# Split f32r products against plain fp32 matmuls in a two-attention pipeline with an expert part

## The chip, the cores and the metric

One core of a Trainium2 chip runs the kernel. The metric is the device time of one execution in microseconds, the median of three runs.

## The reference

The input is 16 images of 16x16 positions with 128 channels, fp32: 256 tokens an image, 4096 in all.

```python
x = x + _L0_conv_ref(_gn(x), ...)      # group norm, 16 heads of 32, windows of 64 tokens, shifted by 4
t = _to_tokens(x)
t = t + _L1_attn_ref(_ln_t(t), ...)    # layer norm, 8 heads of 16, all 256 tokens of an image
t = t + _L1_ffn_ref(_ln_t(t), ...)     # layer norm, 8 experts, the best two of each token
```

The parts that the change touches are the projections of both attentions, `qkv = qkv_weights x`, and the second attention's scores, `dots = einsum('bhqd,bhkd->bhqk', q, k) * scale`, for 8 heads of 256 x 256 an image. All of it is fp32.

## The kernel before, in words

Every engine has a program of its own, written in order by hand, and the engines meet at semaphores. One software pipeline runs over the images: iteration i handles eight stages of eight different images (lags at L345, pipeline at L350). X normalises an image (GpSimd), G makes the first attention's queries, keys and values, A is the first attention, M its output product, the layer norm and the second attention's queries, keys and values, Bm is the second attention's scores and softmax, R its output product, L the router, K the slots of the experts (GpSimd, four indirect DMAs, L583). An iteration has eight steps n = 0 to 7, and at each step every stage with work there issues its piece. Stages A, M and Bm run together with G in the thirteen iterations that start between 74.8 and 518.2 us (the start of an iteration is read from its first second-attention score); R joins in the second of them, L in the third, K in the fourth. After the pipeline comes the expert part (39 tiles of 256 rows), which has no edited line.

An iteration's steps on TensorE, in the order of the code from L1189 on: the second attention's scores of head n (L1193, into pSB at even n, pSA at odd n), at even n the first attention's scores in column groups of 64 (L1211, into pSA), one chunk of G's projection (L1179), the transposes of the head two steps back (L1222), at even n the product with the values in column groups of 32 (L1238), the M products at n = 5 (k), 6 (q) and 7 (v), at odd n the first attention's product with the values in column groups of 64 (L1282), at even n its transposes (L1307), at n = 3 and 7 one of G's two value products.

A split product (L1150) takes fp32 operands apart into a high part (f32r) and the rest (f32r), and adds three single-pass matmuls. The parts of x are made by ScalarE (xnh, L718) and GpSimd (xnl, L571), those of the second layer-normed input t1 by ScalarE (t1h, L689) and VectorE (t1l, L1000), those of the weights once at the start (ScalarE L607, L609, L739; VectorE).

```python
pe.matmul(out_, wh, xh, start=True, stop=False)
pe.matmul(out_, wl, xh, start=False, stop=False)
return pe.matmul(out_, wh, xl, start=False, stop=True)
```

The second attention's keys are evicted by ScalarE (L650) as high parts and by VectorE (L944) as low parts into kst1, and eight DMAs of SP (L442) put each head's 16 rows into a block-diagonal buffer kbd1 with a plane for the high and one for the low part. The queries hold their high parts in the first 64 rows and, by VectorE (L918), low parts in the others. A head's scores are then, for each half of the queries, two f32r matmuls over all 128 rows, high plane and low plane (L1193).

GpSimd also scales the two softmaxes (L549, L557) and clears the buffers at the start (L500, L501, L516). ScalarE evicts G's values to v0 with four operations (L670) and the second attention's values v1 (L633) at step 0. SP's queue issues the constants (L383 to L406), then for each image the kbd0 DMAs of the first attention's keys (L418) and the others.

Of the kernel before, what the change touches and what calls it, by code (L numbers as in the profile page):

```python
# [7 lines left out]
TOK = 256  # L8
# [31 lines left out]
C0_DMAS, C1_DMAS, F_DMAS = 3 * 16, 8 * 16, 16  # L40
# [20 lines left out]
def chunk_use(n):  # L61

    return n + n // NCH
# [49 lines left out]
def hybrid_kernel(nc, x_tok, x_ch, w0, wo0, bo0, pos, mask, ident_d, gmat_d, sel_d, iota_d,  # L113
                  w1, bq1, bk1, bv1, wo1, bo1, rw, rb, f1, f1b, f2, f2b, out):
    f32, f32r, u32 = mybir.dt.float32, mybir.dt.float32r, mybir.dt.uint32
# [3 lines left out]
    with ctx:  # L119
# [73 lines left out]
        wvs = q0[:, 0, 0:2, :].rearrange("p a b -> p (a b)")  # L193
# [7 lines left out]
        w0h = sa_("w0h", [C, 2 * NCH * 128], f32r)  # L201
        w0l = sa_("w0l", [C, 2 * NCH * 128], f32r)
        wvh = sa_("wvh", [C, H0 * D0], f32r)
        wvl = sa_("wvl", [C, H0 * D0], f32r)
        w1h = sa_("w1h", [C, W1COLS], f32r)
        w1l = sa_("w1l", [C, W1COLS], f32r)
# [9 lines left out]
        xnh = sa_("xnh", [C, 2, TOK], f32r)  # L216
        xnl = sa_("xnl", [C, 2, TOK], f32r)
        kst0 = sa_("kst0", [128, NCH, TOK])
        o0 = sa_("o0", [128, NCH, TOK])
        w0s = o0[:, :, :].rearrange("p a b -> p (a b)")  # L220
        xt = sa_("xt", [128, 2, 2, C])
        t1 = sa_("t1", [128, 2, C])
        t1h = sa_("t1h", [C, TOK], f32r)
        t1l = sa_("t1l", [C, TOK], f32r)


        q1 = sa_("q1", [128, 2, 2, TOK], f32r)
        kst1 = sa_("kst1", [128, 2, 2, TOK], f32r)
        kbd1 = [sa_(f"kbd1_{p}", [128, 2, 2, 4, TOK], f32r) for p in range(2)]
# [51 lines left out]
        def bank(name):  # L281
# [12 lines left out]
        z_half, z_kv, z_k1 = sem("z_half"), sem2("z_kv"), sem("z_k1")  # L294
        c_w0h, c_w0l, c_wvh, c_wvl, c_w1s, c_w1h, c_w1l, c_bq, c_bias = (
            sem(n) for n in ("c_w0h", "c_w0l", "c_wvh", "c_wvl", "c_w1s", "c_w1h", "c_w1l", "c_bq", "c_bias"))
        gn_st, gn_ag, gn_sq, gn_e2, gn_mm, gn_cp, gn_q, gn_v, gn_eps, gn_pow = (
            sem(n) for n in ("gn_st", "gn_ag", "gn_sq", "gn_e2", "gn_mm", "gn_cp", "gn_q", "gn_v", "gn_eps", "gn_pow"))
        x_c, x_s, x_h, x_l = sem("x_c"), sem("x_s"), sem("x_h"), sem("x_l")
# [8 lines left out]
        k1_dma = [sem("k1_dma0"), sem("k1_dma1")]  # L308
        m_xb, m_o, m_t, m_st, m_ag, m_eps, m_pow, m_tn, m_T, m_hi, m_lo, m_k, m_khi, m_klo, m_q, m_qhi, m_qlo = (
            sem(n) for n in ("m_xb", "m_o", "m_t", "m_st", "m_ag", "m_eps", "m_pow", "m_tn", "m_T", "m_hi", "m_lo",  # L310
                             "m_k", "m_khi", "m_klo", "m_q", "m_qhi", "m_qlo"))
# [70 lines left out]
        def _(sp):  # L382
# [18 lines left out]
            sp.dma_start(bq1s[:, :], bq1).then_inc(d_c1, 16)  # L401
            sp.dma_start(bk1s[:, :], bk1).then_inc(d_c1, 16)
# [5 lines left out]
            def iteration(X, G, A, M, Bm, R, L, K):  # L408
# [72 lines left out]
        def _(pool):  # L481
            pool.memset(half[:, :], -0.5).then_inc(z_half, 1)
            pool.wait_ge(z_half, 1)
            pool.memset(kbd0[0][:, :, :, :], 0.0)
# [11 lines left out]
            def iteration(X, G, A, M, Bm, R, L, K):  # L496
# [18 lines left out]
                if X is not None and X.j in (2, 3):  # L515
                    pool.memset(kbd1[X.par][:, :, :, :, :].bitcast(f32), 0.0).then_inc(z_k1, 1)  # L516
                for n in range(8):
# [42 lines left out]
                    if X is not None and n == 0:  # L560

                        wait(pool, x_l, X.j)
# [4 lines left out]
                        pool.tensor_tensor(xns[:, :], xns[:, :], grs[:, X.cols(1)].to_broadcast([C, TOK]),  # L567
                                           ALU.mult).then_inc(x_s, 1)
# [33 lines left out]
        def _(a):  # L602
            a.dma_start(gmat, gmat_d).then_inc(d_gm, 16)
            a.dma_start(w0s, w0[:, 0:2 * H0 * D0]).then_inc(d_w0, 16)
            a.dma_start(wvs, w0v).then_inc(d_wv, 16)
            a.wait_ge(d_w0, 16)
            a.activation(w0h[:, :], w0s, ACT.Copy).then_inc(c_w0h, 1)  # L607
            a.wait_ge(d_wv, 16)
            a.activation(wvh[:, :], wvs, ACT.Copy).then_inc(c_wvh, 1)  # L609

            def iteration(X, G, A, M, Bm, R, L, K):
                def keys_or_queries(n):
# [8 lines left out]
                    else:  # L621
                        wait(a, sa_mm, (G.j - 1) * AU)
                        if G.j < 2:
                            a.wait_ge((c_wvl, c_w1l)[G.j], 1)
# [3 lines left out]
                for n in range(8):  # L628
# [14 lines left out]
                    if M is not None and n == 6:  # L643
# [3 lines left out]
                        wait(a, k1_dma[(M.par + 1) % 2],  # L647
                             (M.half + M.par) * 128 if M.j > 0 else 0)
                        for g in range(2):
                            last = a.activation(kst1[:, 0, g, :], pM[:, g * TOK:(g + 1) * TOK], ACT.Identity,  # L650
                                                bias=bk1s[:, g:g + 1])
                        last.then_inc(m_khi, 1)
# [22 lines left out]
                    if M is not None and n == 7:  # L675
# [8 lines left out]
                        last.then_inc(m_qhi, 1)  # L684
# [816 lines left out]
```

## Time and profile before

| | us |
|---|---|
| median of 3 runs (846.45, 847.60, 851.84) | 847.6 |
| the profiled execution | 848.34 |
| its span | 846.4 |
| TensorE busy | 685.5 (81%) |
| VectorE busy | 541.4 (64%) |
| ScalarE busy | 508.9 (60%) |
| GpSimd busy | 479.2 (57%) |
| mean granted clock | 0.931 of 2.4 GHz |

The profiled execution is one of its own, 0.7 us above the median. Its span is the time between its first and last instruction; 1.9 us lie around it. The attention part reaches to about 655 us, the expert part's tiles from 690 to 815, and the rest is the gathering of the output. A matmul in fp32 shows as two records of TensorE, in f32r as one. Times in the rows below are microseconds from the span's start; `[2.86 <-ACT v L670]` means that the engine was idle for 2.86 us ahead of the row and that the end of ScalarE's instruction at L670, which writes v, released it.

### The profile page before, as it was taken

How to read it: one execution, taken by the hardware profiler on the slowest of the kernel's cores; microseconds unless marked ns; L12 is line 12 of the kernel's file. 1: busy time of each engine (PE TensorE's matmuls, PEld its weight loads, DVE VectorE, ACT ScalarE, POOL GpSimd, SP SyncE). 2: the span in 40 equal slices, each digit the busy share in tenths (PEclk: the TensorE clock that was granted, in tenths of full speed). 3: DMA queues.
4: the chain of work that ended last, by engine and by line, in shares of the span. 5: the costliest groups of instructions: out<-in, count | busy, mean ns of one | idle time of the engine just before them, and what ended most of it. 6: DMA issues, size and time to landing. Idle time of an engine off the chain costs nothing. (4 is left out here: it accounts for less than half of the span.)

```text
span 846.4 us, 16815 instructions
## 1 busy us (share of the span) xinstructions
PE 685.5 (81%) x5302; PEld 528.7 (62%) x5302; DVE 541.4 (64%) x1593; ACT 508.9 (60%) x1427; POOL 479.2 (57%) x526
## 2 busy tenths in 40 slices
PE   2787999998989898989889898988776269999820
PEld 2466777776667676767667676766654148888720
DVE  5376767877677786858676777868543435556522
ACT  2556777676766766757666676756654136666510
POOL 8455455547475657556574746464555516666545
PEclk9899999999999999989998999989998579999975
DMA  7112312315132232405041322332172223333238
GB/s 220 34 27 32 58 32 32 101 16 126 45 83 71 57 92 36 118 9 124 21 110 44 83 81 47 96 88 45 58 201 108 92 49 89 89 89 86 73 103 227
DMA packets 63373, 67.45 MB, mean 80 GB/s; under 512 B 11346, under 2 KB 58578, under 8 KB 62770
## 3 DMA queue, kind: packets, MB, share of 16 engines
q1 hardware_dynamic: 54086, 54.05, 26.1%
q0 software_dynamic: 4544, 9.38, 3.3%
q10 hardware_dynamic: 4656, 2.95, 1.3%
q8 instruction: 44, 0.72, 0.4%
q14 instruction: 43, 0.35, 0.1%
HBM read 36.00 MB, written 28.64 MB: 76 GB/s over the span
## 5 line engine op out<-in xcount | busy, mean ns | idle before, releaser
L549 POOL TENSOR_TENSOR pb<-pb,rcb 128x512 f32<-128x512 f32 x128 | 155.5, 1215 | 220.9 <-DVE rcb L845 220.5
L594 POOL DMA_INDIRECT ysl<-yo,dst x78 | 74.6, 957 | 63.1 <-issue 36.0
L1222 PE MATMUL pTB<-ident,pb 128*128 128x128 f32 x512 | 82.1, 284 | 12.6 <-ACT ptb L725 9.3
L711 ACT ACTIVATE pb<-pSB,mxb 128x256 f32<-128x256 f32 x128 | 59.5, 469 | 52.2 <-DVE mxb L953 51.5
L725 ACT ACTIVATE ptb<-pTB 128x512 f32<-128x512 f32 x128 | 77.4, 605 | 15.1 <-PE pOB L1238 10.6
L731 ACT ACTIVATE pta<-pTA 128x512 f32<-128x512 f32 x64 | 38.3, 599 | 77.4 <-PE pTA L1307 77.3
L557 POOL TENSOR_TENSOR pa<-pa,rca 128x512 f32<-128x512 f32 x64 | 66.7, 1042 | 29.3 <-DVE rca L1016 29.3
L1222 PEld LDWEIGHTS pTB<-ident,pb 128*128 128x128 f32 x512 | 57.7, 143 | 36.4 <-issue 27.2
L1152 PE MATMUL pG<-xnh,w0h 128*128 128x256 f32 x120 | 42.0, 350 | 41.8 <-ACT v L670 36.1
L1238 PE MATMUL pOB<-ptb,v 128*32 128x256 f32 x512 | 74.3, 415 | 0.0
L1211 PE MATMUL pSA<-kbd,q 128*64 128x256 f32 x512 | 72.2, 404 | 2.4 <-ACT pb L711 1.7
L583 POOL DMA_INDIRECT slots<-rec,slot x64 | 63.1, 986 | 17.5 <-issue 16.8
L711 ACT ACTIVATE pb<-pSA,mxb 128x256 f32<-128x256 f32 x128 | 59.9, 480 | 19.5 <-DVE mxb L953 18.9
L953 DVE TENSOR_REDUCE mxb<-pSB 128x2 f32<-128x512 f32 x64 | 43.8, 684 | 32.6 <-remote 22.3
L953 DVE TENSOR_REDUCE mxb<-pSA 128x2 f32<-128x512 f32 x64 | 44.2, 691 | 26.8 <-PE pSA L1193 25.3
L1152 PEld LDWEIGHTS pG<-xnh,w0h 128*128 128x128 f32 x120 | 24.0, 200 | 50.6 <-issue 31.6
L969 DVE TENSOR_TENSOR pa<-pSA,bias 128x512 f32<-128x512 f32 x64 | 43.8, 685 | 16.8 <-PE pSA L1211 16.6
L1099 DVE COPY xs<-pG 128x256 f32<-128x256 f32 x39 | 16.6, 424 | 56.1 <-issue 27.5
L1193 PE MATMUL pSB<-kbd,q 128*128 128x256 f32 x256 | 45.7, 302 | 5.4 <-issue 3.7
L1282 PE MATMUL pOA<-pta,v 128*64 128x64 f32 x1024 | 44.8, 231 | 5.8 <-issue 3.3
L1006 DVE TENSOR_REDUCE sma<-pa 128x8 f32<-128x512 f32 x64 | 43.7, 683 | 8.6 <-ACT pa L701 7.9
L1193 PE MATMUL pSA<-kbd,q 128*128 128x256 f32 x256 | 48.4, 313 | 0.0
(213 smaller groups left out, 1909.8 us busy)
## 6 DMA issues: line engine op xcount, KB each, us to landing
slots<-sel_dram SPq DMA_DIRECT2D x16, 1040.0 KB
kbd<-kst SPq DMA_DIRECT2D x64, 128.0 KB, 2.6
kbd<-kst SPq DMA_DIRECT2D x128, 64.0 KB
xt<-slots SPq DMA_DIRECT2D x39, 130.0 KB
xch<-x_ch_dram SPq DMA_DIRECT2D x4, 512.0 KB, 6.7
xt<-x_tok_dram SPq DMA_DIRECT2D x16, 128.0 KB, 2.4
xch<-t SPq DMA_DIRECT2D x16, 128.0 KB, 3.9
fw<-f_dram SPq DMA_DIRECT2D x1, 2048.0 KB, 9.2
```

The lines of the kernel that those rows point to most:

```text
L549: pool.tensor_tensor(pb[:, b, :, :], pb[:, b, :, :], rcb[:, b, :].unsqueeze(2).to_broadcast([128, 2, TOK]), ALU.mult).then_inc(sb_nrm, 1)
L557: pool.tensor_tensor(pa[:, b, :, :], pa[:, b, :, :], rca[:, b, :].unsqueeze(2).to_broadcast([128, 8, WIN]), ALU.mult).then_inc(sa_nrm, 1)
L583: pool.indirect_dma_start(slots, bass.IndirectOffsetOnAxis(ap=slot[:, K.par, k, s:s + 1], axis=0), rec[:, K.par, s, k, :], None).then_inc( ...
L594: pool.indirect_dma_start(ysl, bass.IndirectOffsetOnAxis(ap=dst[:, t % YB, n:n + 1], axis=0), yo[:, t % YB, n, :], None).then_inc(y_dma[t ...
L711: last = a.activation(pb[:, b, qc, :], (pSB, pSA)[n % 2][:, qc * TOK:(qc + 1) * TOK], ACT.Exp, bias=mxb[:, b, qc:qc + 1], accum_out=smb[:, ...
L725: a.activation(ptb[:, k % 3, :, :], pTB[:, :].rearrange("p (a b) -> p a b", a=2), ACT.Copy).then_inc(tb_ev, 1)
L953: v.tensor_reduce(mxb[:, b1, :], bank[:, :].rearrange("p (a k) -> p a k", a=2), AX.X, ALU.max, negate=True).then_inc(sb_max, 1)
L1152: pe.matmul(out_, wh, xh, start=True, stop=False)
L1193: mm = pe.matmul((pSB, pSA)[n % 2][:, qc * TOK:(qc + 1) * TOK], q1[:, Bm.par, n // 4, qc * 128:(qc + 1) * 128], kbd1[Bm.par][:, part, n // ...
L1211: mm = pe.matmul(pSA[WIN * w:WIN * w + WIN, cc * TOK:(cc + 1) * TOK], q0[:, A.par, 2 * hf + cc, t:t + WIN], kbd0[A.par][:, 2 * hf + cc, :, ...
L1222: mm = pe.transpose(pTB[:, kc * TOK + qc * 128:kc * TOK + (qc + 1) * 128], pb[:, k % PBUFS, qc, kc * 128:(kc + 1) * 128], ident[:, :])
L1238: mm = pe.matmul(pOB[r:r + PAD1, g * TOK:(g + 1) * TOK], v1[:, J.par, kc, h * PAD1:(h + 1) * PAD1], ptb[:, h % 3, kc, :], start=(kc == 0), ...
```

## The change

All split products become one plain fp32 matmul each: 8 chunks of 256 columns and 2 of 512 of G, and M's four of 256 for k and q and two for v. The inputs are kept whole: xn instead of xnh and xnl, t1f instead of t1h and t1l, and the weights are loaded without a split (wqk0, wv0) or, for the second attention, copied by ScalarE into a layout with 32 columns a head, of which 16 are zero (wqk1, wv1). The second attention's keys and queries are evicted by ScalarE alone, 32 rows a head, to k1 and q1; a head's scores are two fp32 matmuls over these 32 rows. kbd1, its DMAs and its memsets go. At the start SP loads the biases bq1 and bk1 with eight DMAs (16 rows each) in place of two, and waits for GpSimd's zeros ahead of them.

```diff
-            def split_product(out_, wh, wl, xh, xl):
-                pe.matmul(out_, wh, xh, start=True, stop=False)
-                pe.matmul(out_, wl, xh, start=False, stop=False)
-                return pe.matmul(out_, wh, xl, start=False, stop=True)
...
-                        pe.wait_ge(x_l, G.j + 1)
+                        pe.wait_ge(x_s, G.j + 1)
...
-                    split_product(projection(G, chunk_use(n))[:, 0:TOK], w0h[:, c * 128:(c + 1) * 128], w0l[:, c * 128:(c + 1) * 128],
-                                  xnh[:, G.par, :], xnl[:, G.par, :]).then_inc(g_mm, 1)
+                    pe.matmul(projection(G, chunk_use(n))[:, 0:TOK], wqk0[:, c * 128:(c + 1) * 128], xn[:, G.par, :],
+                              start=True, stop=True).then_inc(g_mm, 1)
...
                         if n == 0:
-                            pe.wait_ge(m_qlo, Bm.j + 1)
-                            pe.wait_ge(k1_dma[Bm.par], Bm.half * 128 + 128)
+                            pe.wait_ge(m_qev, Bm.j + 1)
...
+                        r, g = PAD1 * (n % 4), n // 4
                         for qc in range(2):
-                            for part in range(2):
-                                mm = pe.matmul((pSB, pSA)[n % 2][:, qc * TOK:(qc + 1) * TOK],
-                                               q1[:, Bm.par, n // 4, qc * 128:(qc + 1) * 128],
-                                               kbd1[Bm.par][:, part, n // 4, n % 4, :],
-                                               start=(part == 0), stop=(part == 1))
+                            mm = pe.matmul((pSB, pSA)[n % 2][:, qc * TOK:(qc + 1) * TOK],
+                                           q1[r:r + PAD1, Bm.par, g, qc * 128:(qc + 1) * 128],
+                                           k1[r:r + PAD1, Bm.par, g, :], start=True, stop=True)
...
-                            pe.wait_ge(m_lo, M.j + 1)
+                            pe.wait_ge(m_tf, M.j + 1)
...
-                            mm = split_product(pM[:, g * TOK:(g + 1) * TOK], w1h[:, c:c + 128], w1l[:, c:c + 128],
-                                               t1h[:, :], t1l[:, :])
+                            mm = pe.matmul(pM[:, g * TOK:(g + 1) * TOK],
+                                           wqk1[:, 1 if n == 5 else 0, 4 * g:4 * g + 4, :, :].rearrange("p h t d -> p (h t d)"),
+                                           t1f[:, :], start=True, stop=True)
...
-                    if X is not None and n == 4:
-                        pool.wait_ge(x_h, X.j + 1)
-                        pool.tensor_tensor(xnl[:, X.par, :], xns[:, :], xnh[:, X.par, :].bitcast(f32),
-                                           ALU.subtract).then_inc(x_l, 1)
...
-                    if X is not None and n == 3:
-                        wait(a, g_mm, (X.j - 1) * GU)
-                        a.wait_ge(x_s, X.j + 1)
-                        a.activation(xnh[:, X.par, :], xns[:, :], ACT.Copy).then_inc(x_h, 1)
...
-                    if M is not None and n == 5:
-                        v.wait_ge(m_hi, M.j + 1)
-                        v.tensor_tensor(t1l[:, :], pM[:, 0:TOK], t1h[:, :].bitcast(f32),
-                                        ALU.subtract).then_inc(m_lo, 1)
...
-                if M is not None:
-                    wait(sp, m_klo, M.j + 1)
-                    if M.j < 2:
-                        sp.wait_ge(z_k1, M.j + 1)
-                    for h in range(8):
-                        rows = slice(D1 * h, D1 * h + D1)
-                        sp.dma_start(kbd1[M.par][rows, :, :, h % 4, :].bitcast(f32), kst1[rows, :, :, :].bitcast(f32))\
-                          .then_inc(k1_dma[M.par], 16)
...
-            sp.dma_start(bq1s[:, :], bq1).then_inc(d_c1, 16)
-            sp.dma_start(bk1s[:, :], bk1).then_inc(d_c1, 16)
+            sp.wait_ge(z_w1, 1)
+            for r in range(4):
+                rows, of_head = slice(PAD1 * r, PAD1 * r + D1), slice(D1 * r, D1 * r + D1)
+                sp.dma_start(bq1s[rows, :], bq1[of_head, :]).then_inc(d_c1, 16)
+                sp.dma_start(bk1s[rows, :], bk1[of_head, :]).then_inc(d_c1, 16)
```

TensorE's order before, the odd step 3 with the start of step 4, in an iteration with G, A, M and Bm (pTA and pTB take transposes, pSA and pSB scores, pG projections, pOA the first attention's output; kbd_1 is a block-diagonal key buffer, in the 64-row lines that of the first attention):

```order
L1307 MATMUL pTA<-ident,pa 128x128 x4
L1193 MATMUL pSA<-kbd_1,q 128x256 x4
L1152 MATMUL pG<-xnh,w0h 128x256
L1153 MATMUL pG<-xnh,w0l 128x256
L1154 MATMUL pG<-xnl,w0h 128x256
L1222 MATMUL pTB<-ident,pb 128x128 x4
L1282 MATMUL pOA<-pta,v 64x64 x8
L1152 MATMUL pG<-wvh,xnh 128x512
L1153 MATMUL pG<-wvh,xnl 128x512
L1154 MATMUL pG<-wvl,xnh 128x512
L1193 MATMUL pSB<-kbd_1,q 128x256 x4
L1211 MATMUL pSA<-kbd_1,q 64x256 x4
```

The same place after; the line numbers are those of the changed kernel:

```order
L1244 MATMUL pTA<-ident,pa 128x128 x4
L1131 MATMUL pSA<-k,q 128x256 x2
L1118 MATMUL pG<-xn,wqk 128x256
L1159 MATMUL pTB<-ident,pb 128x128 x4
L1219 MATMUL pOA<-pta,v 64x64 x8
L1273 MATMUL pG<-wv,xn 128x512
L1131 MATMUL pSB<-k,q 128x256 x2
L1148 MATMUL pSA<-kbd_1,q 64x256 x4
```

The four score passes are two matmuls over 32 rows, the three passes of a product are one. Nothing changes its place. The 32-row scores stand between transposes and a product over all 128 rows at odd steps, and ahead of a column group at the even step.

SP's queue at the start before (the last constants, then the kbd0 DMAs of the first image):

```order
L401 DMA bq1s<-bq_dram 128x2
L402 DMA bk1s<-bk_dram 128x2
L403 DMA bv1s<-bv_dram 128x2
L404 DMA rws<-rw_dram 128x8
L405 DMA rbs<-rb_dram 128x16
L406 DMA iota<-iota_dram 128x8
L418 DMA kbd_0<-kst 32x4x256 x4
```

And after, from the second pair of bias DMAs of four:

```order
L395 DMA bq1s<-bq_dram 16x2
L396 DMA bk1s<-bk_dram 16x2
L395 DMA bq1s<-bq_dram 16x2
L396 DMA bk1s<-bk_dram 16x2
L395 DMA bq1s<-bq_dram 16x2
L396 DMA bk1s<-bk_dram 16x2
L397 DMA bv1s<-bv_dram 128x2
L398 DMA rws<-rw_dram 128x8
L399 DMA rbs<-rb_dram 128x16
L400 DMA iota<-iota_dram 128x8
L412 DMA kbd_0<-kst 32x4x256 x4
```

Six more DMAs stand ahead of the first image's keys.

## Rows read from the trace of the kernel before

**Rows 1.** By window: length; busy (count) of PE, PEld, DVE, ACT, POOL; clock; DMA.
```profile
138.30:172.80 34.50, 32.50 (x290) 24.87 (x289) 26.55 (x71) 26.05 (x80) 18.59 (x19) 1.00 0.30 70
...
438.80:478.80 40.00, 35.87 (x293) 27.12 (x293) 28.02 (x79) 26.39 (x81) 23.28 (x27) 0.91 0.27 67
...
207.80:554.80 347.00, 310.26 (x2630) 234.81 (x2629) 255.30 (x713) 236.22 (x713) 207.58 (x232) 0.96 0.29 71
```

**Rows 2.** TensorE's waits from 210 to 550: total us, times, longest.
```profile
PE pG L1152 <- ACT v L670: 26.9, 17, 2.9
PE pM L1152 <- DVE t1l L1000: 3.1, 9, 0.5
PE pG L1152 <- ACT kst L620: 2.9, 9, 0.3
```

**Rows 3.** TensorE's timeline at step 0: start, duration, line, operands, count.
```profile
443.95 0.55 PE L1152 MATMUL pG<-xnh,w0h 128*128 128x256 f32 x1 [2.86 <-ACT v L670]
```

**Rows 4.** The same stretch on SP's queue, GpSimd and ScalarE.
```profile
431.49 5.11 SPq L442 DMA_DIRECT2D kbd<-kst  x8
...
439.47 0.96 POOL L583 DMA_INDIRECT slots<-rec,slot  x1 [0.30 <-issue]
...
441.51 0.60 ACT L633 ACTIVATE v<-pM 128x512 f32<-128x512 f32 x1 [2.22 <-remote]
```

**Rows 5.** Busy time in the window behind that wait (columns of Rows 1).
```profile
443.10:449.90 6.80, 5.95 (x26) 4.33 (x26) 2.54 (x6) 4.24 (x12) 3.46 (x6) 0.50 0.00 0
```

**Rows 6.** TensorE's timeline, an odd step with f32r products.
```profile
417.05 0.60 PE L1307 MATMUL pTA<-ident,pa 128*128 128x128 f32 x4
417.41 0.72 PE L1193 MATMUL pSA<-kbd,q 128*128 128x256 f32 x4
417.96 0.28 PE L1152 MATMUL pG<-xnh,w0h 128*128 128x256 f32 x1
418.08 0.28 PE L1153 MATMUL pG<-xnh,w0l 128*128 128x256 f32 x1
```

**Rows 7.** TensorE's timeline in the expert part, plain fp32 matmuls.
```profile
741.38 1.03 PE L1383 MATMUL pSA<-xs,ws 128*128 128x256 f32 x4
742.25 1.03 PE L1383 MATMUL pTA<-xs,ws 128*128 128x256 f32 x4
```

**Rows 8.** TensorE's timeline around a column group of step 6.
```profile
430.16 0.28 PE L1193 MATMUL pSB<-kbd,q 128*128 128x256 f32 x1
430.36 1.08 PE L1211 MATMUL pSA<-kbd,q 128*64 128x256 f32 x8
431.38 0.66 PE L1222 MATMUL pTB<-ident,pb 128*128 128x128 f32 x4
431.79 0.37 PE L1152 MATMUL pG<-xnh,w0h 128*128 128x256 f32 x1
431.99 0.28 PE L1153 MATMUL pG<-xnh,w0l 128*128 128x256 f32 x1
```

**Rows 9.** TensorE's waits, from 60 to 104 (first row) and from 560 to 640.
```profile
PE pSB L1193 <- DMA kbd<-kst: 1.6, 1, 1.6
...
PE pTB L1222 <- ACT ptb L725: 5.8, 6, 2.0
PE pSB L1193 <- issue: 2.6, 1, 2.6
PE pM L1152 <- DVE t1l L1000: 2.5, 2, 1.9
...
PE pM L1152 <- DVE q L918: 0.9, 1, 0.9
```

**Rows 10.** Timeline of the start: TensorE and SP's queue.
```profile
23.80 0.58 PE L1152 MATMUL pG<-xnh,w0h 128*128 128x256 f32 x1 [4.71 <-ACT v L670]
...
14.11 0.43 SPq L401 DMA_DIRECT2D bq1s<-bq_dram  x1
...
17.35 2.73 SPq L418 DMA_DIRECT2D kbd<-kst  x4
```

More of the change, by code:

```diff
@@ L215, in hybrid_kernel @@
         xns = sa_("xns", [C, TOK])
-        xnh = sa_("xnh", [C, 2, TOK], f32r)
-        xnl = sa_("xnl", [C, 2, TOK], f32r)
+        xn = sa_("xn", [C, 2, TOK])
         kst0 = sa_("kst0", [128, NCH, TOK])
         o0 = sa_("o0", [128, NCH, TOK])
-        w0s = o0[:, :, :].rearrange("p a b -> p (a b)")
         xt = sa_("xt", [128, 2, 2, C])
         t1 = sa_("t1", [128, 2, C])
[L223 to L229, printed above, removed]
+        t1f = sa_("t1f", [C, TOK])
+        q1 = sa_("q1", [128, 2, 2, TOK])
+        k1 = sa_("k1", [128, 2, 2, TOK])
         v1 = sa_("v1", [128, 2, 2, H1 * PAD1])
@@ L645, in iteration @@
                         a.wait_ge(m_k, M.j + 1)
-                        wait(a, k1_dma[(M.par + 1) % 2],
-                             (M.half + M.par) * 128 if M.j > 0 else 0)
+                        wait(a, sb_mm, (M.j - 1) * BU)
                         for g in range(2):
-                            last = a.activation(kst1[:, 0, g, :], pM[:, g * TOK:(g + 1) * TOK], ACT.Identity,
+                            last = a.activation(k1[:, M.par, g, :], pM[:, g * TOK:(g + 1) * TOK], ACT.Identity,
                                                 bias=bk1s[:, g:g + 1])
-                        last.then_inc(m_khi, 1)
+                        last.then_inc(m_kev, 1)
                     for J, u in collected(A, M, n):
@@ L913, in iteration @@
                         v.tensor_copy(slot[:, K.par, :, :], slotf[:, :, :]).then_inc(q_slot, 1)
-                    if M is not None and n == 7:
-                        v.wait_ge(m_qhi, M.j + 1)
-                        for g in range(2):
-                            last = v.scalar_tensor_tensor(q1[64:, M.par, g, :], pM[64:, g * TOK:(g + 1) * TOK],
-                                                          bq1x[64:, g:g + 1], q1[64:, M.par, g, :].bitcast(f32),
-                                                          ALU.add, ALU.subtract)
-                        last.then_inc(m_qlo, 1)
                     if M is not None and n == 3:
@@ L939, in iteration @@
                                         t1b[:, R.par, :, :], ALU.add).then_inc(r_t, 1)
-                    if M is not None and n == 6:
-                        v.wait_ge(m_khi, M.j + 1)
-                        for g in range(2):
-                            last = v.scalar_tensor_tensor(kst1[:, 1, g, :], pM[:, g * TOK:(g + 1) * TOK],
-                                                          bk1s[:, g:g + 1], kst1[:, 0, g, :].bitcast(f32),
-                                                          ALU.add, ALU.subtract)
-                        last.then_inc(m_klo, 1)
                     if M is not None and n == 3:
@@ L1333, in iteration @@
                         if G.j == 0:
-                            pe.wait_ge(c_wvl, 1)
+                            pe.wait_ge(d_wv, 16)
                         pe.wait_ge(g_ev, projection_read(G, value_use(pr)))
-                        split_product(projection(G, value_use(pr))[:, :], xnh[:, G.par, pr * 128:(pr + 1) * 128],
-                                      xnl[:, G.par, pr * 128:(pr + 1) * 128], wvh[:, :], wvl[:, :]).then_inc(g_mm, 1)
+                        pe.matmul(projection(G, value_use(pr))[:, :], xn[:, G.par, pr * 128:(pr + 1) * 128], wv0[:, :],
+                                  start=True, stop=True).then_inc(g_mm, 1)
                     if L is not None and n == 1:
```

83 lines of the change are left out of this document (36 added, 47 removed).

## Prediction

> **What bounds the kernel now.** Read the busy shares by window first: they separate the stages. In the iterations before the slot stage joins (the first window of [rows 1]) TensorE is busy 32.5 of 34.5 us and no other engine passes 27. Once it has joined, from 207.8 on, the dearest iteration takes 40.0 us, TensorE works 35.9 of it, and the granted clock has fallen to 0.91 (the second window). So TensorE's own sequence bounds the attention part, and what is left over is waiting. The table of TensorE's waits names it [rows 2]: 26.9 us in 17 times behind ScalarE's eviction of v (L670), then 3.1 for t1l and 2.9 for kst. From 207.8 to 554.8, where nine iterations lie, the mean clock is 0.96 (the third window).
>
> The timeline shows where the large wait stands. At step 0 TensorE has a head's transposes behind it and starts the next projection only at 443.95, after 2.86 us of idleness [rows 3]. ScalarE reaches v late because its eviction of the other v (L633) started at 441.51 after 2.22 us on a "remote" release; the last of GpSimd's four indirect DMAs (L583) ran from 439.47 to 440.43, just before [rows 4]. TensorE's semaphore signals seem to be held while these run, and to arrive about 1 us after the last; ScalarE then has 2.3 us of evictions to do. The idleness is followed by a stretch at 1.2 GHz: 0.50 granted from 443.1 to 449.9, from the end of that wait on [rows 5].
>
> **The change, part by part.** All sums go against the profiled execution: 848.34 us, of which the span is 846.4. It lies 0.7 above the median of 847.6, so I add the difference to the median.
>
> *Projections.* A single-pass f32r matmul of 256 columns comes 0.118 us after the one before: 417.96, 418.08 [rows 6]. Plain fp32 of 256 columns over 128 rows is seen in the expert part: four records, two matmuls, from 741.38 to 742.25, so 0.432 each [rows 7]. A split product is 3 x 0.118 = 0.354, plus about 0.085 where its first pass follows an fp32 instruction (431.79 to 431.99 is 0.20, [rows 8]). In an iteration four of G's chunks follow the scores, which are f32r already: 4 x 0.07, the other four are even (0.44 against 0.43). The two 512-column values go from three passes of 0.235 (twice the columns) to 0.864: 0.25 together, with one first pass saved. G: +0.53. M's six products by the same rule: +0.28.
>
> *Scores.* A head has four f32r passes, 0.47, and 0.085 for the first after an fp32 transpose: 0.56. It gets two fp32 matmuls, 0.864. +0.31 for each of 8 heads: +2.45.
>
> The new ones use 32 of the array's 128 rows, which no row of the trace has. The nearest are the 64-column groups (L1211). Going in, the last full record takes 0.20 instead of 0.118 (430.16 to 430.36); the group of eight records takes 1.02 where four pairs of 0.216 would be 0.864; and coming out four transposes take 0.41 (431.38 to 431.79) against 0.36 elsewhere (417.05 to 417.41): 0.08 + 0.16 + 0.05 for two switches, near 0.15 each [rows 6, 8]. If a 32-row group costs likewise, there are 11 further switches (two at odd steps, one at steps 0, 2 and 4, where a column group follows anyway): 11 x 0.165 with the f32r first passes, +1.8. From below nothing: the columns streamed are the same, so fewer rows give no gain that any row shows. From above 0.30 a switch, both halves at full price: +3.3. I take 0.165, the price of the nearest row. The Trainium skill (TensorEngine Tiling (Array Packing), Tiling Modes, Key Properties) says that changing the mode drains TensorE: it agrees in sign with the column groups here and has no price; by it alone the switch costs something, without it the iteration is 1.8 us shorter.
>
> TensorE's own work so grows by 0.53 + 0.28 + 2.45 + 1.8 = 5.1 us in a full iteration (3.3 to 6.6).
>
> *What absorbs it.* The small waits inside one of the nine iterations are t1l 3.1/9, kst 2.9/9 and some 0.7 for the shorter v waits and the rest of that table [rows 2]: 1.4 as shown. Each costs about 0.15 more than it shows, because a pass is drawn 0.28 long and the next could follow after 0.118 [rows 6]: near 2. I count 1.6 of it as absorbed: t1l, k-lo and q-lo leave VectorE altogether, and the others are filled by TensorE's later arrival. The large wait at step 0 shrinks by what TensorE does more between GpSimd's indirect DMAs and the stuck point, the work of steps 7 and 0: two heads with switches, a value and M's v, 1.5 us. It does not vanish, since the release hangs on GpSimd and ScalarE. With less idleness the clock falls less: 4% of 347 us [rows 1] is 13.9 us, 1.5 for each of nine iterations, of which I count 1.4. Net for each of the nine: 5.1 - 1.6 - 1.5 - 1.4 = +0.6, together +5.4. The three iterations from 104.3 to 207.8 lie ahead of the first hold, at full clock: they show 2.0 us idle of 34.5, 2.6 with the same correction, and lose all of it: +2.5, together +7.5.
>
> *The k1 DMAs.* Eight descriptors of 64 KB an image leave SP's queue. TensorE waited for them 1.58 us once [rows 9] and 2.6 near the end, where the releaser reads "issue" and the transfers are the only condition left; elsewhere they are hidden. The first full iteration: 5.1 - 1.8 - 1.6 = +1.7. Of the last three, the one without G stands in waits for ptb of 5.8 us [rows 9], which swallow its dearer scores, and loses a t1l wait: -0.5. In the next 2.6, 0.6 of t1l and 0.9 of q go and 2.4 of scores come: -1.7. The last has dearer scores and little else: +1.4. Together -0.8. The two with projections alone: +0.5.
>
> *The start.* ScalarE's xnh and GpSimd's xnl stand between xns and TensorE's first product, and at the second image xnh (L718) stands ahead of v (L670) on ScalarE, so that TensorE waits 4.71 us for v until 23.80 [rows 10]; four chunks later, at 27.57, the first attention's scores begin. These go. The next limit is SP: six more small DMAs at 0.47 us (0.43 and the gap behind it; the one of 14.11 stands in [rows 10]) stand ahead of the kbd DMAs, which began at 17.35 and took 2.73: now 20.0 to 22.8, landed about 24.8. -2.8. If the start were bound by TensorE instead, it would be near -1.
>
> *At nothing:* xnl (0.72 us of GpSimd an image), the two memsets of kbd1, and 2.2 us of VectorE's low parts beyond the waits counted: both engines idle over a quarter of an iteration [rows 1]. The expert part has no edited line.
>
> Sum: -2.8 + 0.5 + 1.7 + 7.5 + 5.4 - 0.8 = +11.5. 847.6 + 11.5 = 859.1, say 859 us, +1.4%.
>
> **Rivals.** *The switch is free (no change).* The 32-row pair runs like any other fp32 pair. Then 1.8 goes from each of the first four full iterations, and from the nine with a hold what the wait at step 0 doesn't take back: 1.2 of it if a third comes back (11.5 - 7.2 - 10.8 = -6.5, 841), nothing if all does (+4.3, 852). The middle is 846. For it: no row shows 32 rows to be slow. Against: every change of shape in the trace costs.
>
> *The hold goes (faster).* The eight k1 DMAs are issued from 431.49 on, over 5.11 us, into the time of the indirect DMAs [rows 4]. If these transfers are what delays TensorE's signals, the 2.86 us and the slow stretches leave nine iterations: each is then 5.1 - 1.6 - 2.9 - 1.5 = -0.9 instead of +0.6, so 846; with free switches 13 x 1.8 less, 822; midway 834. It decides for faster by over 1% once a switch costs less than about 0.12. Against: the last of them is issued by 436.6, four us before the hold ends.
>
> *Dearer (far slower).* The wait at step 0 and the slow clock stay, because the release at step 0 moves with TensorE's work (GpSimd's order waits on it): the nine iterations take +3.5 instead of +0.6, +26: 885. Switches at 0.30 give +1.5 in 13 iterations: 878. The Trainium skill (TensorE: Matmul & The Clock Gate, Part 3) says that weight loads overlap running matmuls only when their row groups differ; the two matmuls of a head share theirs, so each pair would show a load, which would speak for this rival. The expert matmuls of [rows 7], all on the same 128 rows, follow each other at 0.216 a record with no load between, so the trace speaks against it here.
>
> **How the numbers follow.** Forecast +0.7 to +2.5% 0.45; free switch 0.28; hold gone 0.14; dearer 0.13. Kernels that differ by less than 1% can hardly be told apart here: three runs of this one spread over 5 us. Below 839 (faster by over 1%) lie the hold's case and a little of the free switch: 0.15. Between 839 and 856: most of the free switch and a tenth of the forecast: 0.36. Above: 0.49. The range leaves out the outer half of the two outer rivals: 834 to 884. The forecast's own range is 853 to 868.
>
> **What would show it.** Right: projections at 0.43 us a chunk; a head's pair at 0.86 plus 0.1 to 0.2 at each side; periods of 36.5 to 37.5 us before the slot stage and 38 to 41 after; v waits at step 0 near 1.4 us; clock near 1.00 in the nine iterations; scores starting near 24.8. Wrong: a head's pair at 0.86 flat or at 1.1 and more; periods below 36 with the slot stage (hold gone), or above 42; kbd DMAs that no longer bound the start.

## The result and the profile after

| | before | after |
|---|---|---|
| median of 10 runs each, us | 850.18 | 870.44 |
| ratio, 95% interval | | 1.0227 (1.0192 to 1.0262) |
| profiled execution, us | 848.34 | 868.02 |
| span, us | 846.4 | 866.2 |
| TensorE / VectorE / ScalarE / GpSimd busy, us | 685.5 / 541.4 / 508.9 / 479.2 | 762.2 / 495.4 / 510.2 / 462.6 |

The changed kernel is 2.3% slower. The direction and the range of the prediction (834 to 884) hold; the size doesn't: 11.5 us were forecast, and the two profiled executions lie 19.7 us apart. The 870.4 also lies above the 853 to 868 that the prediction gave as its forecast's own range.

The page of the changed kernel, head and granted clock in 40 slices:

```profile
span 866.2 us, 16059 instructions
...
PE 762.2 (88%) x5046; PEld 522.4 (60%) x5046; DVE 495.4 (57%) x1510; ACT 510.2 (59%) x1410; POOL 462.6 (53%) x511
...
PEclk9899999999999999999999999999797669999975
```

TensorE is busy 76.7 us more in a time that is 19.8 us longer: it worked where it had waited. One digit of the clock row stands for 21.7 us: through the attention part it shows 0.9 of full speed or more in every slice but the second, up to about 606 us, and then falls, in the last two iterations of the pipeline.

By window (columns as in [rows 1]); the windows are cut at the first second-attention score of an image, so the first answers to the first of [rows 1], the second holds the same nine iterations as the last of [rows 1], and the others are the three that drain the pipeline:

```profile
139.46:177.57 38.11, 38.11 (x274) 25.07 (x273) 23.80 (x67) 26.67 (x79) 17.95 (x19) 1.00 0.17 51
216.13:572.14 356.01, 349.19 (x2486) 229.78 (x2485) 229.94 (x666) 237.54 (x702) 202.90 (x224) 1.00 0.19 58
572.14:605.13 32.99, 32.99 (x257) 22.23 (x256) 26.30 (x74) 22.26 (x66) 19.59 (x22) 1.00 0.12 42
605.13:638.46 33.33, 30.42 (x165) 20.71 (x164) 12.54 (x52) 16.18 (x52) 16.45 (x21) 0.85 0.23 77
638.46:664.30 25.84, 23.38 (x110) 13.93 (x110) 9.39 (x45) 13.26 (x43) 12.07 (x15) 0.80 0.42 136
```

In the first window TensorE has no gap at all. In the nine iterations it has 6.8 us of gaps, which the table of its waits from 216 to 572 puts in one row, against the 26.9, 3.1 and 2.9 us of [rows 2]:

```profile
PE pG L1118 <- ACT v L646: 6.8, 9, 1.0
```

The drain before the change, for comparison (the same three iterations):

```profile
554.76:593.25 38.49, 33.13 (x262) 24.41 (x263) 28.75 (x78) 21.73 (x63) 20.77 (x23) 0.87 0.23 58
593.25:623.20 29.95, 21.13 (x173) 16.15 (x171) 15.75 (x64) 18.46 (x59) 18.05 (x22) 1.00 0.27 65
623.20:643.05 19.85, 15.91 (x110) 11.18 (x110) 8.93 (x42) 11.64 (x39) 9.90 (x13) 0.91 0.79 263
```

So the 19.8 us of the two spans come together as follows, by the starts of the same instructions in the two traces ("the last" ends with the last score record of the second attention):

| stretch | before, us | after, us | difference | forecast |
|---|---|---|---|---|
| to the first attention's first scores | 27.57 | 26.03 | -1.5 | -2.8 |
| from there to the second attention's first scores | 47.27 | 42.60 | -4.7 | -1.1 |
| first full iteration | 29.46 | 33.26 | +3.8 | +3.3 |
| the three ahead of the first hold | 103.50 | 114.24 | +10.7 | +7.5 |
| the nine behind it | 346.96 | 356.01 | +9.1 | +5.4 |
| without G | 38.49 | 32.99 | -5.5 | -0.5 |
| the next | 29.95 | 33.33 | +3.4 | -1.7 |
| the last | 19.85 | 25.84 | +6.0 | +1.4 |
| expert part and output | 203.35 | 201.90 | -1.5 | 0 |

(The forecast's +1.7 for the first full iteration is shown here as +3.3, with the 1.6 us of the k1 DMAs in the row above, where the wait stood.)

What a step costs now is in TensorE's timeline, an odd step (columns as in [rows 6], which it answers to):

```profile
153.37 0.60 PE L1244 MATMUL pTA<-ident,pa 128*128 128x128 f32 x4
153.90 1.13 PE L1131 MATMUL pSA<-k,q 32*128 32x256 f32 x4
154.96 0.70 PE L1118 MATMUL pG<-xn,wqk 128*128 128x256 f32 x2
155.49 0.60 PE L1159 MATMUL pTB<-ident,pb 128*128 128x128 f32 x4
```

From start to start the transposes take 0.53, the head's pair over 32 rows 1.06, the projection 0.53. The prediction had 0.864 for the pair and 0.432 for the projection, and the first experiment below shows the same transposes at 0.43 ahead of a pair over 128 rows. That is 0.10, 0.19 and 0.10 more: two switches, 0.195 each.

And an even step, which answers to [rows 8]:

```profile
425.39 0.66 PE L1159 MATMUL pTB<-ident,pb 128*128 128x128 f32 x4
425.88 0.60 PE L1118 MATMUL pG<-xn,wqk 128*128 128x256 f32 x2
426.41 1.06 PE L1175 MATMUL pOB<-ptb,v 128*32 128x256 f32 x8
```

Here the transposes take 0.49 and the chunk 0.53, together 1.02. In [rows 8] the same transposes took 0.41 (431.38 to 431.79) ahead of an f32r pass. This small difference is most of what the forecast of TensorE's own work had wrong, as the experiments show.

### The profile page after: what moved, and what is told of

It reads as the page before. It is cut to its first block and busy times, and to the rows that moved or that the text cites. A ratio compares the mean times of both kernels' runs of the same rounds, so it can differ in the third digit from the quotient of the medians.

```text
span 866.2 us, 16059 instructions
## 1 busy us (share of the span) xinstructions
PE 762.2 (88%) x5046; PEld 522.4 (60%) x5046; DVE 495.4 (57%) x1510; ACT 510.2 (59%) x1410; POOL 462.6 (53%) x511
## 5 line engine op out<-in xcount | busy, mean ns | idle before, releaser
L1118 PE MATMUL pG<-xn,wqk 128*128 128x256 f32 x240 | 80.3, 417 | 12.8 <-ACT v L646 9.4
L1131 PE MATMUL pSB<-k,q 32*128 32x256 f32 x256 | 73.9, 408 | 0.0
L1131 PE MATMUL pSA<-k,q 32*128 32x256 f32 x256 | 73.0, 404 | 0.0
L1175 PE MATMUL pOB<-ptb,v 128*32 128x256 f32 x512 | 71.1, 401 | 0.0
L1131 PEld LDWEIGHTS pSB<-k,q 32*128 32x128 f32 x256 | 43.4, 188 | 27.9 <-issue 12.3
L1118 PEld LDWEIGHTS pG<-xn,wqk 128*128 128x128 f32 x240 | 36.6, 192 | 36.1 <-issue 28.9
L1148 PEld LDWEIGHTS pSA<-kbd,q 128*64 128x64 f32 x512 | 31.7, 138 | 37.6 <-issue 21.6
L1131 PEld LDWEIGHTS pSA<-k,q 32*128 32x128 f32 x256 | 42.9, 186 | 15.6 <-issue 11.3
```

The lines of the kernel that those rows point to most:

```text
L1118: pe.matmul(projection(G, chunk_use(n))[:, 0:TOK], wqk0[:, c * 128:(c + 1) * 128], xn[:, G.par, :], start=True, stop=True).then_inc(g_mm, 1)
L1131: mm = pe.matmul((pSB, pSA)[n % 2][:, qc * TOK:(qc + 1) * TOK], q1[r:r + PAD1, Bm.par, g, qc * 128:(qc + 1) * 128], k1[r:r + PAD1, Bm.par, ...
L1148: mm = pe.matmul(pSA[WIN * w:WIN * w + WIN, cc * TOK:(cc + 1) * TOK], q0[:, A.par, 2 * hf + cc, t:t + WIN], kbd0[A.par][:, 2 * hf + cc, :, ...
L1175: mm = pe.matmul(pOB[r:r + PAD1, g * TOK:(g + 1) * TOK], v1[:, J.par, kc, h * PAD1:(h + 1) * PAD1], ptb[:, h % 3, kc, :], start=(kc == 0), ...
```

## Experiments

All ratios are to the kernel before, run on the same chip in the same session.

| run | median, us | ratio (95% interval) |
|---|---|---|
| changed kernel, scores over 128 rows, heads mixed | 838.20 | 0.9866 (0.9829 to 0.9903) |
| before, first attention's projections plain | 843.57 | 0.9933 (0.9890 to 0.9976) |
| before, indirect DMAs spread | 804.82 | 0.9470 (0.9444 to 0.9497) |
| changed kernel, indirect DMAs spread | 854.03 | 1.0049 (1.0012 to 1.0086) |
| changed, 128 rows mixed, spread | 817.19 | 0.9634 (0.9583 to 0.9685) |
| before, projections plain, spread | 806.67 | 0.9520 (0.9480 to 0.9561) |
| changed, block-diagonal keys | 839.94 | 0.9898 (0.9867 to 0.9929) |
| changed, block-diagonal keys, spread | 817.74 | 0.9631 (0.9587 to 0.9674) |
| before, f32r scores over 32 rows, spread | 827.60 | 0.9741 (0.9685 to 0.9797) |
| before, the chain of indirect DMAs at step 2 | 820.52 | 0.9672 (0.9626 to 0.9718) |

### What the 32 rows cost

The edit leaves the operands' other rows in the sum:

```diff
-                                           q1[r:r + PAD1, Bm.par, g, qc * 128:(qc + 1) * 128],
-                                           k1[r:r + PAD1, Bm.par, g, :], start=True, stop=True)
+                                           q1[:, Bm.par, g, qc * 128:(qc + 1) * 128],
+                                           k1[:, Bm.par, g, :], start=True, stop=True)
```

> The changed kernel, with the second attention's scores taken over all 128 rows of q1 and k1 (a group of four heads in one sum) instead of the head's 32: the scores are other numbers, everything else is the same, two fp32 matmuls a head. Theory A (each change between 32 and 128 rows costs TensorE about 0.2 us, 11 of them a full iteration): a full iteration's own work falls by about 2.1 us; the four iterations ahead of the first hold become 35.5 to 36.5 us instead of 38, the nine with a hold about 38 (the wait for v comes back in part), the whole about 850 to 858. Theory B (the price lies in the four passes of fp32 alone, 32 rows or 128): iterations stay within 0.3 us, the whole within 0.5% of the changed kernel.

Measured: 838.2 us, 32 us below the changed kernel and 1.3% below the kernel before. The window that took 38.11 us takes 36.09, and the nine iterations 341.65 in place of 356.01 (38.0 each); by both theory A holds, and its 850 to 858 for the whole was too timid. Its timeline, same step as above:

```profile
148.17 0.60 PE L1244 MATMUL pTA<-ident,pa 128*128 128x128 f32 x4
148.60 1.03 PE L1131 MATMUL pSA<-k,q 128*128 128x256 f32 x4
149.47 0.59 PE L1118 MATMUL pG<-xn,wqk 128*128 128x256 f32 x2
149.90 0.60 PE L1159 MATMUL pTB<-ident,pb 128*128 128x128 f32 x4
```

0.43, 0.87 and 0.43 in place of 0.53, 1.06 and 0.53: 0.39 for the two switches of an odd step. Of the whole gain of 30.3 us between the two profiled spans, 14.4 came from the nine iterations, 7.6 from the four ahead of them, and 9.9 from the three that drain the pipeline, where I had put nothing; 1.6 are lost elsewhere. The clock of the last two of the three stays at 1.00 here, where the changed kernel has 0.85 and 0.80:

```profile
581.48:609.29 27.81, 23.42 (x166) 17.90 (x165) 13.49 (x54) 16.10 (x51) 16.56 (x20) 1.00 0.26 87
609.29:631.32 22.03, 17.50 (x110) 11.77 (x109) 9.23 (x45) 13.48 (x45) 12.34 (x15) 1.00 0.49 159
```

### The projections alone

In the kernel before, G's products become `pe.matmul(..., wqk0[...], xn[...], start=True, stop=True)`, and xnh, xnl, the split of w0 and its waits go, as in the change:

```diff
-                    split_product(projection(G, chunk_use(n))[:, 0:TOK], w0h[:, c * 128:(c + 1) * 128], w0l[:, c * 128:(c + 1) * 128],
-                                  xnh[:, G.par, :], xnl[:, G.par, :]).then_inc(g_mm, 1)
+                    pe.matmul(projection(G, chunk_use(n))[:, 0:TOK], wqk0[:, c * 128:(c + 1) * 128], xn[:, G.par, :],
+                              start=True, stop=True).then_inc(g_mm, 1)
```

> The kernel before, with only the first attention's projections as plain fp32 (xn, weights whole; no xnh, xnl); scores and the second attention's projections stay split, with the k1 DMAs. Theory A (the f32r pass behind an fp32 instruction costs nothing net, since the instruction ahead is left as much earlier; so each 256-column chunk is 0.08 dearer and each value 0.15): TensorE's own work in an iteration +0.9 us, seen in all eight chunks. Theory B (the forecast's: 0.085 a hand-over is saved): +0.5, seen only at the odd chunks. Both: scores at the start begin 4 to 5 us earlier, wait for v at step 0 stays above 2 us. Whole: A 848 to 853, B 843 to 848.

Measured: 843.57 us; the wait for v stays (25.1 us in the nine iterations). The time as a whole fell into theory B's range, because the part up to the second attention's first scores gained 6.4 us (68.47 against 74.84) and not only the start's 4.1 (23.50 against 27.57). What tells the theories apart is the step itself, an even one, in TensorE's timeline:

```profile
176.52 0.66 PE L1201 MATMUL pTB<-ident,pb 128*128 128x128 f32 x4
177.01 0.60 PE L1158 MATMUL pG<-xn,wqk 128*128 128x256 f32 x2
177.54 1.06 PE L1217 MATMUL pOB<-ptb,v 128*32 128x256 f32 x8
```

1.02 for transposes and chunk. In the kernel before the same two take 0.95, of which the transposes have 0.41 and the first pass 0.21:

```profile
147.46 0.66 PE L1222 MATMUL pTB<-ident,pb 128*128 128x128 f32 x4
147.87 0.37 PE L1152 MATMUL pG<-xnh,w0h 128*128 128x256 f32 x1
148.08 0.28 PE L1153 MATMUL pG<-xnh,w0l 128*128 128x256 f32 x1
...
148.41 0.41 PE L1238 MATMUL pOB<-ptb,v 128*32 128x256 f32 x2
```

An odd chunk takes 0.43 here (first two lines) and 0.36 before (from 417.96 in [rows 6] to the third line):

```profile
181.33 0.59 PE L1158 MATMUL pG<-xn,wqk 128*128 128x256 f32 x2
181.76 0.60 PE L1201 MATMUL pTB<-ident,pb 128*128 128x128 f32 x4
...
418.32 0.60 PE L1222 MATMUL pTB<-ident,pb 128*128 128x128 f32 x4
```

So a plain chunk is 0.07 to 0.08 dearer at every step, not only at the odd ones: theory A. What an f32r pass seems to lose behind an fp32 instruction, that instruction has gained by being left 0.08 earlier.

### The hold at step 0

To see what TensorE's own work costs where nothing hides it, the four indirect DMAs of an image are issued one at a time, at steps 6 and 7 and at steps 0 and 2 of the next iteration:

```diff
                     if n == 6 and K is not None:
-                        for s in range(2):
-                            for k in range(2):
-                                pool.indirect_dma_start(
+                        owed.extend((K.par, s, k) for s in range(2) for k in range(2))
+                    for _ in range(len(owed) if K is not None and K.j == B - 1 else min(len(owed), n in (0, 2, 6, 7))):
+                        par, s, k = owed.pop(0)
+                        pool.indirect_dma_start(
...
```

In the kernel before:

> The kernel before, with GpSimd's four indirect DMAs of an image spread over steps 6, 7, 0 and 2 of the iterations instead of all at step 6. Theory A (TensorE's signals are held while a chain of indirect DMAs runs, and the 4.9 us of the chain make the 2.9 us wait and the slow clock behind it): the waits for v fall below 1 us each, the granted clock in the nine iterations goes to 0.99 or more, the nine are 35 to 37 us instead of 38.6, the whole 820 to 835. Theory B (the wait belongs to ScalarE's order or to the k1 DMAs, not to the chain): within 1% of 850.

In the changed kernel:

> The changed kernel with the same spreading. Theory A (TensorE's own work of 38.8 us is the bound of an iteration there, and only 0.7 us of wait is left): the nine iterations fall by at most 0.7 us each, the whole by at most 1%: 860 to 868. Theory B (the chain costs the changed kernel as much as the kernel before): 840 to 850.

Measured: 804.82 and 854.03 us. The kernel before gains 5.3%, the changed one 1.7% (from 1.0227 to 1.0049 of the kernel before). The nine iterations of the kernel before, by window, and TensorE's longest waits in them (from 210 to 520):

```profile
207.49:522.32 314.83, 297.79 (x2630) 227.29 (x2629) 259.93 (x712) 234.43 (x713) 209.30 (x231) 1.00 0.32 78
```

```profile
PE pG L1154 <- ACT v L672: 6.8, 15, 0.7
PE pM L1154 <- DVE t1l L1002: 3.1, 9, 0.5
```

35.0 us an iteration in place of 38.6, the 26.9 us behind v down to 6.8, and the clock at 1.00 in place of 0.96. That is theory A in these three numbers, and the transfers of k1 are all still there: they don't make the hold. The whole lies below theory A's 820 to 835, since the nine iterations give only 32.1 of the 43.8 us between the profiled executions; the drain gives 6.1, and the expert part, where no line differs, 5.3. In the changed kernel the same nine:

```profile
214.81:561.91 347.10, 347.10 (x2486) 229.59 (x2485) 229.80 (x666) 239.48 (x703) 204.93 (x224) 1.00 0.19 60
```

38.57 us each, all of it TensorE's work, 1.0 less than with the chain. The 854.0 lie between the two theories: the nine iterations fell by a little more than the 0.7 that theory A allowed, and the last two of the drain by 7.4 together, which it had left out. With the hold gone on both sides the change costs 49 us (804.8 to 854.0) where with it it costs 20. Most of that is the cover that the hold gave: in the nine iterations the change costs 32.3 us without it and 9.1 with it. Of the rest some 6 us lie in the expert part, and no run explains them.

### Both together, and a version that computes everything

The same spreading was put on the first two experiments.

> The changed kernel with both edits: scores over all 128 rows (a sum over four heads, other numbers) and GpSimd's indirect DMAs spread. Theory A (the switches cost 2.0 to 2.2 us of TensorE in each of 13 iterations and nothing hides that once the hold is gone; the iterations come to TensorE's own work, 36.5 us in place of 38.6): 820 to 830. Theory B (much of what the 128 rows gave before came by way of the hold): 835 to 850.

Measured: 817.19 us, a little below theory A's range; every one of the nine iterations is 36.54 us, TensorE without a gap.

> The kernel before, with the first attention's projections plain and the indirect DMAs spread. Theory A (plain projections cost TensorE 0.9 us an iteration, of which its remaining waits of some 3 us take about half; the start gains 5 to 6 us): 800 to 808, within 1% of the kernel before with spreading alone (804.8). Theory B (the waits take all of it): 796 to 800.

Measured: 806.67 us, theory A: within the noise of 804.8. What plain projections cost TensorE and what they save at the start are about equal.

Then the scores over 128 rows with proper zeros. The evicted keys go by four DMAs an image into a block-diagonal fp32 buffer, as in the kernel before but with one plane:

```diff
+                if M is not None:
+                    wait(sp, m_kev, M.j + 1)
...
+                    for h in range(4):
+                        rows = slice(PAD1 * h, PAD1 * h + PAD1)
+                        sp.dma_start(kbd1[M.par][rows, :, h, :], kst1[rows, :, :]).then_inc(k1_dma[M.par], 16)
...
-                                           q1[r:r + PAD1, Bm.par, g, qc * 128:(qc + 1) * 128],
-                                           k1[r:r + PAD1, Bm.par, g, :], start=True, stop=True)
+                                           q1[:, Bm.par, g, qc * 128:(qc + 1) * 128],
+                                           kbd1[Bm.par][:, g, n % 4, :], start=True, stop=True)
```

> The changed kernel with the second attention's keys in a block-diagonal fp32 buffer again, one plane, filled by four DMAs an image (128 KB each), and the scores as two plain fp32 matmuls over 128 rows: every output is computed. Theory A (the 32-row switches were the loss, the DMAs are hidden but for the first and the last images, up to 4 us together): 837 to 844, faster than both kernels. Theory B (the 838 us with mixed heads came from leaving the DMAs out as well): 848 to 860.

> The same with GpSimd's indirect DMAs spread over steps 6, 7, 0 and 2. Theory A: TensorE's own 36.5 us in each iteration is the bound again, 816 to 824. Theory B (k1 DMAs add to the waits): above 828.

Measured: 839.94 and 817.74 us, theory A in both, and within 2 us of the runs with mixed heads. The DMAs are hidden, and plain fp32 without the 32 rows is 1.0% faster than the kernel before. The fastest kernel of the study that computes every output is the kernel before with spread indirect DMAs, 804.8 us, with or without plain projections in the first attention.

### The 32 rows without fp32

> The kernel before with the indirect DMAs spread, and each of its four f32r score passes taken over 32 of the 128 rows (the low parts of the queries are left out, so the scores are other numbers); the passes, their columns and all else are the same. Theory A (the price belongs to the change of the array's shape, whatever the passes): TensorE's own work +2 us an iteration, of which its remaining waits of 3 us take up to half: 815 to 832 against 804.8. Theory B (the price of 32 rows comes with fp32 alone): within 0.5% of 804.8.

```diff
+                            r = 32 * (n % 4)
...
-                                               q1[:, Bm.par, n // 4, qc * 128:(qc + 1) * 128],
-                                               kbd1[Bm.par][:, part, n // 4, n % 4, :],
+                                               q1[r:r + 32, Bm.par, n // 4, qc * 128:(qc + 1) * 128],
+                                               kbd1[Bm.par][r:r + 32, part, n // 4, n % 4, :],
```

Measured: 827.60 us, 22.8 us above the 804.8 of the same kernel over 128 rows (0.9741 and 0.9470 of the kernel before): theory A, though not by its sum. Between the profiled executions the thirteen full iterations are only 0.9 us longer each, 11.8 together, since the waits take the rest; the drain is 10.9 longer and the expert part 3.8. What a switch costs is read from the timeline:

```profile
153.94 0.60 PE L1310 MATMUL pTA<-ident,pa 128*128 128x128 f32 x4
154.47 0.73 PE L1196 MATMUL pSA<-kbd,q 32*128 32x256 f32 x4
155.14 0.39 PE L1154 MATMUL pG<-xnh,w0h 128*128 128x256 f32 x1
155.36 0.28 PE L1155 MATMUL pG<-xnh,w0l 128*128 128x256 f32 x1
```

The transposes ahead take 0.53 where [rows 6] have 0.36, the four f32r passes 0.67 where they have 0.55, and the first pass behind 0.22 where it has 0.12: 0.39 again, with the same four f32r passes.

### The chain's length or its place

> The kernel before with GpSimd's four indirect DMAs of an image in one chain again, but eleven microseconds later, at step 2 of the next iteration instead of step 6. Theory A (a chain of about 5 us holds TensorE's signals wherever it stands, and engines that wait for them stop): iterations stay at 37 to 40 us, the whole 830 to 850. Theory B (only the place at steps 7 and 0, ahead of ScalarE's two v evictions, makes it dear): iterations of 35 to 36 us, 804 to 815.

```diff
-                    for _ in range(len(owed) if K is not None and K.j == B - 1 else min(len(owed), n in (0, 2, 6, 7))):
+                    for _ in range(len(owed) if n == 2 or (K is not None and K.j == B - 1) else 0):
```

Measured: 820.52 us, between the theories. The nine iterations are 35.1 to 37.0 us, 36.0 in the mean, and TensorE's waits behind v come to 17.0 us, none over 1.5:

```profile
PE pG L1154 <- ACT v L672: 17.0, 16, 1.5
```

So moving the chain as a whole gives about 28 of the 44 us, and the other 16 come only with spreading it. The trace also shows what the chain holds up:

```profile
436.59 0.42 DVE L929 TENSOR_TENSOR t<-pM,xt 128x256 f32<-128x256 f32 x1 [0.61 <-PE pM L1301]
439.19 0.50 PE L1154 MATMUL pG<-wvh,xnh 128*128 128x512 f32 x1 [0.33 <-ACT kst L622]
439.81 0.96 POOL L585 DMA_INDIRECT slots<-rec,slot  x1 [0.30 <-issue]
440.00 0.63 PE L1195 MATMUL pSB<-kbd,q 128*128 128x256 f32 x4
441.84 0.69 DVE L955 TENSOR_REDUCE mxb<-pSB 128x2 f32<-128x512 f32 x1 [1.14 <-PE pSB L1195]
```

VectorE's maximum (last line) waits for TensorE's semaphore alone. TensorE had left the scores at 440.55, yet the maximum starts 1.29 us later, 1.07 after the end of the last indirect DMA. In the midst of the chain a signal of ScalarE still reaches TensorE at once (kst ends at 439.14, TensorE starts at 439.19), and in the first of the four DMAs one of TensorE still reaches VectorE (436.59). So it is TensorE's later signals that come late, at step 2 as at step 6, and what hangs on them differs with the place.

## Why the prediction was right or wrong

**The step that failed** is the sentence on the projections that a split product costs 3 x 0.118, "plus about 0.085 where its first pass follows an fp32 instruction". The 0.085 is in the rows, but it isn't a cost: the instruction ahead of an f32r pass is left 0.07 to 0.08 sooner (transposes of 0.41 against 0.49, and of 0.36 against 0.43). I read the second half of a pair and not the first, and counted the 0.085 as saved wherever fp32 took the pass's place: eight times in the scores, five in G, and in M's +0.28 as well, 1.1 us an iteration in these three terms. With it TensorE's own work was mis-sized: 5.1 us more in a full iteration were forecast, 6.4 measured, near the upper end of the 3.3 to 6.6 that the prediction allowed.

| TensorE's own work in a full iteration, us | forecast | measured | from |
|---|---|---|---|
| scores, four f32r passes against two fp32 matmuls | +2.45 | +3.1 | 8 x (0.864 - 0.472); with the transposes ahead, 0.43 + 0.87 against 0.36 + 0.55 |
| switches | +1.8 | +2.0 | 38.11 - 36.09, first experiment |
| G | +0.53 | +0.9 | steps of the second experiment, and two values at 0.15 |
| M | +0.28 | +0.35 | three steps of 0.96 and 0.97 against 0.90, 0.83 and 0.81 |
| together | +5.1 | +6.4 | 31.7 to 38.1 |

(The 31.7 is the kernel before's 34.5 less the 2.8 us by which five of its steps are longer than the same step without a wait.)

That the total came out no further off is in part luck. The sum was 8.3 us short: 7.4 in the thirteen full iterations and 4.7 in the three that drain the pipeline, less 2.3 up to the second attention's first scores and 1.5 in the expert part. With 1.3 us more of own work in each of the nine iterations, and all else as argued, the forecast's +5.4 there would by this estimate have been +17; it came to +9.1 because the waits gave way by more than the prediction had counted.

**The switch** was sized well from the column groups: 0.165 forecast, 0.195 measured, in fp32 and in f32r alike. The Trainium skill (TensorEngine Tiling (Array Packing), Tiling Modes, Key Properties) has it that changing the mode drains TensorE; the traces agree in that each change costs time: an odd step of fp32 has 0.10 us more on the group ahead, 0.19 on the pair and 0.10 on the group behind. It is this term that makes the change slower: without it, in the seventh run, the ratio is 0.99. *The switch is free* fell with the first experiment; the 839.9 us of the seventh, which has no such switch, lie just below the 841 to 852 that the prediction gave for this rival. Of the prediction's own signs the pair, the clock and the iterations with the slot stage came as written; those before it take 38.1 us and not 36.5 to 37.5, and the wait at step 0 shows 0.8 and not 1.4.

**What absorbs it** was undersized in the nine iterations and about right in the three. In the nine, 1.6 + 1.5 + 1.4 = 4.5 us were to be taken back of 5.1; of 6.4 some 5.4 were, since the waits inside the iteration went altogether, the wait at step 0 fell by 2.2 (26.9 and 6.8 us over nine), and the clock rose to 1.00 outright. The net is +1.0 in place of +0.6. In the three the prediction had 2.6 us taken back and 2.8 were, until no gap was left: +3.6 each in place of +2.5 is the mis-sized own work.

**The start** went as argued in kind. TensorE's wait ahead of the first scores ends with the kbd DMAs, which come behind the small ones:

```profile
26.03 1.97 PE L1148 MATMUL pSA<-kbd,q 128*64 128x256 f32 x8 [5.62 <-DMA kbd<-kst]
...
14.38 2.08 SPq L395 DMA_DIRECT2D bq1s<-bq_dram  x1
...
21.29 2.73 SPq L412 DMA_DIRECT2D kbd<-kst  x4
```

One of the eight took 2.08 us, so they began at 21.29, not at 20.0. With the two small DMAs of before (second experiment) the scores begin at 23.50. Behind it, up to the second attention's first scores, 4.7 us went where I had counted 1.1: the k1, t1l and q waits, 1.58, 0.86 and 0.97 in the trace of before, make 3.4 of them, and only the first was in the sum.

**The end** was wrong in all three of its terms, by -5.0, +5.1 and +4.6. The iteration without G runs without a gap and at full clock (32.99 us busy of 32.99; before 33.1 of 38.5, at 0.87). The next one has TensorE waiting for GpSimd's pa, which stands behind the indirect DMAs, and its clock falls to 0.85 over the window, then to 0.80:

```profile
609.90 0.66 PE L1244 MATMUL pTA<-ident,pa 128*128 128x128 f32 x4 [2.07 <-POOL pa L541]
```

At 0.85 and 0.80 the two windows lose 5.0 and 5.2 us of full speed; before they lost 0 and 1.8. With the DMAs spread the changed kernel takes 29.7 and 22.1 us there in place of 33.3 and 25.8, so the chain has a part in it. The 32 rows have another: over 128 rows the two take 27.8 and 22.0 us with the chain and 24.9 and 20.5 without it, at a clock of 1.00 throughout. Why the clock falls in the changed kernel stays open: the run over 128 rows has the same wait for pa, 2.9 us long, and its clock doesn't fall.

**The other rivals.** *The hold goes*, for want of k1 DMAs, did not happen: the changed kernel has none, and its wait at step 0 is still there, shrunk to 0.8 us; the third experiment removes the hold with all of them in place. *Dearer* did not happen either: the wait gave way. What none of the rivals had is that the wait worked the other way, as a cover that kept the change's price at 20 us in place of 49.

## What to carry to other kernels

Read a change of type or shape on TensorE over the instruction ahead and the one behind together, from start to start, and never by the first record alone. Count the changes of the array's shape that an edit adds: a head's pair gained nothing by its 32 rows (1.06 us against 0.87 over 128), and with its two neighbours it cost 0.39 more. And before an edit to the busiest engine is judged, look whether a wait that both versions have hides its price: here it hid 23 of 32 us in the nine iterations.

## What had not been expected of the hardware

Four indirect DMAs issued one behind the other by GpSimd cost the kernel before 44 us of 849, measured against the same four spread; 16 of them are left when the whole chain stands at step 2. That TensorE's signals arrive only 1.1 us after the last of them is read from a "remote" wait of ScalarE at step 6 [rows 4] and from VectorE's maximum at step 2; what in the chain delays them no run shows.

The switch between 32 and 128 rows costs the same 0.39 us a pair with two-record fp32 matmuls and with f32r passes, so it belongs to the array's shape and not to the type.
